# Two streams of a model tower share a pair of PSUM banks, with 64-row up-projections and a new instruction order

## The diff under test

The tokenizer's bank and D's bank become the two halves of one tensor `pTD`. The layer norms and fc1/fc2 of D, and the tokenizer, keep to their own half. The experts of D use both: a token half each for router and up-projection, which run as 64-row tiles on an unpadded 128 x 256 input `x6`; the down-projection goes into the second bank. So the experts of block b start after the tokenizer of block b + 4, and the tokenizer of block b + 5 starts after the experts of block b. In block 7 the experts alternate between `pTD` and `pA`; in block 6 they have one pair where they had a ring of two banks. The gates are spread into two banks and copied four experts at a time. The `ORDER` strings of all engines are new. Cut to its core:

```diff
-    if stage == "D" and row >= LAST - 1:
+    if stage == "D" and row == LAST:
         return (... ["up1_0", "up1_1", "mask1", "down1_0"] ...)
...
-        ylz = x6z = xz
+        ylz = xz
+        x6 = lnoD
...
-        pT, pA, pB, pC, pD = (... (("T", 1), ("A", 2), ("B", 2), ("C", 2), ("D", 1)))
+        pTD, pA, pB, pC = (... (("TD", 2), ("A", 2), ("B", 2), ("C", 2)))
+        pT, pD = pTD[:, 0:1, :], pTD[:, 1:2, :]
...
+        def moe_pair(b, e):
+            return pA if b == LAST and e % 2 else pTD
+
+        def mask_pair(b):
+            return pB if b == LAST else pTD
...
             def ln6_out(b):
-                for x_ in range(2):
-                    last = ts(x6z[half(x_), x_, :], lnoD[half(x_), :], w("g_m", half(x_)), w("be_m", half(x_)), ALU.mult, ALU.add)
-                last.then_inc(sem["x6_ready"], 1)
+                ts(x6[:, :], lnoD[:, :], w("g_m"), w("be_m"), ALU.mult, ALU.add).then_inc(sem["x6_ready"], 1)
...
             def tok(b):
+                if b >= 5:
+                    pe.wait_ge(sem["y1e"], nth("y1e", b - 5))
...
             def logit1(b):
                 pe.wait_ge(sem["x6_ready"], nth("x6_ready", b))
-                for t in range(NT):
-                    last = mm(pD[:, 0, E * t:E * t + E], x6z[:, t // 2, ...], w("wr1"), start=True, stop=True)
+                if b + 4 < NB:
+                    pe.wait_ge(sem["lnT_out"], nth("lnT_out", b + 4))
+                for t in range(2):
+                    for x_ in range(2):
+                        last = mm(pTD[:, x_, E * t:E * t + E], x6[half(x_), 128 * t:128 * t + 128], w("wr1", half(x_)), start=True, stop=True)
...
             def mask1(b):          # TensorE; ScalarE copies pair by pair: 2 x (128 x 1024) for 4 x (128 x 512)
-                for i in range(4):
+                for i in range(2):
...
-                    for e in range(2):
-                        last = mask_bc(1, 2 * i + e, banks[i % per][:, HALF * e:HALF * e + HALF])
+                    for e in range(4):
+                        last = mask_bc(1, 4 * i + e, pair[:, e // 2, HALF * (e % 2):HALF * (e % 2) + HALF])
...
             def up1(b, e):
-                ring = moe_banks(b)
+                pair, n = moe_pair(b, e), 2 if b == LAST else 1
...
-                mm(ring[e % len(ring)], w("w1_1", cols=(128 * e, 128 * e + 128)), x6z[:, :, :], start=True, stop=True).then_inc(sem["hid1_done"], 1)
+                for x_ in range(2):
+                    last = mm(pair[:, x_, 0:HALF], w("w1_1", half(x_), (128 * e, 128 * e + 128)), x6[half(x_), :], start=True, stop=True)
+                last.then_inc(sem["hid1_done"], 1)
...
             def down1(b, e):
-                    last = mm(bank[half(x_), 0:HALF], w("w2_1", ...), hidb[:, e % 2, ...], start=True, stop=True)
+                    last = mm(pair[half(x_), 1, 0:HALF], w("w2_1", ...), hidb[:, e % 2, ...], start=True, stop=True)
```

More of the change, by code:

```diff
@@ L72 @@
     "lg0_done": 1, "lg0_in": 1, "r0": 2 * NT + 8, "e0": 1, "mask0": 1, "mp0": 4, "mt0_done": 1, "mt0_in": 1, "mbc0_done": 2, "mbc0_in": 2,
-    "lg1_done": 1, "lg1_in": 1, "r1": 2 * NT + 8, "e1": 1, "mask1": 1, "mp1": 4, "mt1_done": 1, "mt1_in": 1, "mbc1_done": 4, "mbc1_in": 4,
+    "lg1_done": 1, "lg1_in": 1, "r1": 2 * NT + 8, "e1": 1, "mask1": 1, "mp1": 4, "mt1_done": 1, "mt1_in": 1, "mbc1_done": 2, "mbc1_in": 2,
     "hid0_done": 9, "gelu0": 18, "w2_0_done": 9, "y0": 9, "acc0": 8,
@@ L118 @@
     "PE": (
[L119 to L128, removed]
+        "TTTTTTTTTTTTATTTAATAATAATAATAATAAATAAAATTAAAATAAAAAAAAAAAAAAATATATATATBABTBTBTBBBBBTBBTBAABTBAABBABA"
@@ new lines @@
+        "ATBABBAABABABAABATABTACTCATCACACACCAAAAAAAAAAAAAAAATAAATBABTTBBTBBBTBTAABABAAABAABTAAAABAABAABABBABA"
+        "AAAAAAACCABCABCATBCTDBADAATDAADAAADABDABDATBDABCTDCBTDBDTBCDBCTBBBBACBAACCABATBAAABAABAAABAATBATATBA"
+        "BAAADADAAAAABDBDADADAADAAAAAADBADBCCDBADCCDABDACBDBDCBDCDBDBCDBCDBTDBTDBAADTBCDBAADCCTDBTBDAATADBADT"
+        "BADTAABDAABDAATADBABTBTABAAAAATADAADABDADBADAADADAAAAADABDABDABDABDCCDCCDBDCDCDCDBDBCDBCTDBADBATDBCD"
+        "BTADBADTADTBDACBDCTDBAATDBTDAADBAABAAABATBATBTABAAAAATADAADABDADBADAADADAAAAADABDABDABDABDCCDCCDBDCD"
@@ L129 @@
+        "CDCDBDBCDBCTDBADBATDBCDBTADBADTADTBDACBDCTDBAATDBTDAADBAABAAABATBATBTABAAAAATADAADABDADBADAADAADAAAA"
+        "ADABDABADBCDCBDCCDBDCDBCDBCDBDCADBCDBAADBDBDACBDAACCDBADABADABAADBADAABADBDADBADABADADAAAAAABDADBADA"
+        "ADADAAAAADBDABAADDBDCCDCBDCDBDCBDCBDCDBDBCBDBCDBBBDBCDBCCDBBDBBDBBBDBBDBBDBBDDDBDDDDDDDDDDDDDDDDCCDC"
+        "CDDCDCDCDDCDCDDCDCCDDDDDDDDDDDDDDDCDDDDCDDDDCDDDCDCDDDDDDDDDDDDDDDDDDDDDDDDDDDDDDDDD"
     ),
     "Activation": (
-        "TTTTTTAAAATTTTTAAAAAAATAAAAAAAAAAAAAAAAAABAATTBBBTBBTBTBBBBBBTBAAAAAAAAACATAAAAAACCAACCACAACACATTTTA"
@@ L132 @@
[L132 to L136, removed]
@@ L137 @@
-        "BDEBDDCBBDBCDBCBCCCBDBDBDCDCBBDBBEEEBDDEEDDDDEDEEDEEEDEEEDEEDDCDDCDCCCCDDDCDCDEEEEDDDEDEDDDEDEEEDEED"
-        "DEEEDDEDDDDDDDDDDDDDDDDDDDDD"
+        "TTTTTTAAAATTTTTTAAAAAAAAAAAAAAAAAAAAAAATTTBAATAATBBBBBBTBBBBBBBTCTAAACCACCAACACAACAAAAAAAAAAAAEAEEAE"
+        "TETBAATEAAEEBBEBTBBEBEEBEBBEAAAAAAAEAAEAAABAAABTADAAAAAAADBDTDBDTABCAAADTTBBCBBCBCCBCCCBBETEEEBAAAAA"
+        "AEAAAEAAADDBADEEEDAADAEAAEAEAAAEAEDBEEDBDBDAABDCAADDBBCTBDBCBCCBTDCTDCCDBTDTBEEDEEBBTAAAAAAEAEAAAEAA"
+        "EDBDADEAADADAAEEAAAEAAEDBEEEDBDABADAADCDDBBCTDBCBCCBDTBDTDDCBTCTDCBBEEEEBTAAAAAAEAAAEAEAAEDBDADEAADA"
@@ L139 @@
+        "DAAEEAAAEAAEDBEEEDBDABADAADCDDBBCTDBCBCCBDTBDTDDCBTCTDCBBEEEEBTAAAAAAEAAAEAEAAEDBDADEAADEADAAEAEAAAE"
+        "AEDBEEDBAADAABDDCBDBDCBBDCBCCBCDCCDBDDBEEEEDBAAAAAAEAAAAAADDBAEDEAAEDEADAAEAAAEAEADBEEEEDBDDBDBDCDBB"
+        "BCDBCBCCBCDBBDCCDBBDBBEEEDEBEDDEDDDEEDEEDEEDEEDEEDDDCDCCDDCCDCDCCDDDEEEDEDDEDEEDEEDEEDEEDEEDEDDDDDDD"
+        "DDDDDDDDDDDD"
     ),
     "DVE": (
-        "TTTTTTTTTTTTAAAATAAAAAATAAAAAAAAAAAAAAAAAAAATATTTTTTTTAAAAAAAABTBBBBBBBBBBBBBBTAAAABAAAAATBAAABAAATA"
-        "AABTBAAATTAAAABABTATTTBCTCCCCCCCCCCCCAATAAAACBAACCBBCBBBBBBBBBBBCCBCCAAACAAAAAAAAAACBAAACAAACBAAACAA"
@@ L143 @@
[L143 to L152, removed]
+        "TTTTTTTTTTTTAAAATAAAAAATAAAAAAAAATAAAATAAAATAAATTATTTTATAAATBAABBAABBBBBBBBBBBTBTTTTBAAATBAAABAAAATT"
@@ new lines @@
+        "TBAABAAAAAABAAABAAAAABTACCCCCCCCCCCCCCCCACACATACCCCABACAABBTCBBBBBBBBBBBTTTTCBCCCAAAACCAAAAATCBAAACA"
+        "AAAAATTBAAACAAAAACBCABCCCCCCCCCCTBCCBCTDDDAABDAABDATDDDCBAAABBDBBCCBDDBBBBBBBCBBCCCTAAAACAABATCCCAAC"
+        "AAACBTAAAAAAATTBAAAAAAATCACBCCCTTCDDDDDCCCCCDDDDDDBCCCCCCCDCCCCCCCCCCCADCBCACTDBACDACCABDABDAACBBDBB"
+        "CCBBBBBBBBDCBBCDCCTAAADDDAAACBTCCCCADAAACBAADADDDAAABAAATDAAATADDTAABATTCACBCCCCCTCCCTTCDDDDDCDDDDDD"
+        "CCBCCCCCDCCCCCCACDACBCACDACBCCDAATAACDBCCDCDBBBBCCBDBBBBBCBBDBCBCCTDAAADDAAAADTBAADCDDDBACCCCDAACADD"
@@ new lines @@
+        "AABAAATAAAABATTAAATTCACBCCCCCTCCCTTCDDDDDCDDDDDDCCBCCCCCDCCCCCCACDACBCACDACBCCDAATAACDBCCDCDBBBBCCBD"
+        "BBBBBCBBDBCBCCTDAAADDAAAADTBAADCDDDBACCCCDAACADDAABAAATAAAABATTAAATTCACBCCCCCTCCCTTCDDDDDCDDDDDDCCBC"
+        "CCCCCCDCCCCACACDACBACCCDABCAAADCCBDCBBDBBCBBBBBDBBBCCBABDCCCDCAAADAADDAAACBACCCCAACAAADBAAAADAAABADD"
+        "DAAACADCCBDDCDDDDDCCCCCDDDDDDCCBCCCCCCDCCCCCCCCDABCACCACADCCBDCDCCBDCBDCBBDBBCCBBBDBBBBBBCCBCCDDDBCB"
+        "BCCCCCDBBDBDDDBCCDCCDDCBCDDDDDDDDDDDCCCCCCCDCCCDCCCCCDCCCDCCCCCDCCCDCDCCDDCDCCDDCCCCDCDCCDDDCCCDDDDD"
@@ L153 @@
+        "DDDDDDDDDCCCCCCCDCCCDCCCCCDCCCDCCCCCDCCCDCCCCCDCDCCDCDDDDDDDDDDDDDDDDDDDDDDDDDDDDDDD"
     ),
     "Pool": (
[L155 to L158, removed]
+        "TTTTTTTTTTBBTBTBBTTBBBBBCCCCCBBTCCCCTBCBCBBCCCCCCTTBBDBBDBBCDTBBBTBCCCCCBCCCDCCCCCCDBCCTTDBDBDBBDCDD"
@@ L159 @@
+        "DBBDBTDBBCCTCCCCBCCCDCCCDCBCDBCCDTTDBBDCDDDBDBDBTBBCCTCCCCBCCCDCCCDCBCDBCCDTTDBBDCDDDBDBDBTBBCCTCCCC"
+        "BCCCCDCCCDBCCDBCDBBDDCDDDBBDBDCBCCCCBCCCDCCCCDBCCDCDCBDBDBBDCDDBBBBBDBBDCCBCCCCDCDCCCDCDCCCDCCDDDCDD"
+        "DCCCDCDCCCDCDCCCDCDCCCDCDDDDDDDDDDDD"
     ),
     "SP": (
-        "AAAACCCEEECCCCECACECAECECECECECECECECECEEAACCCEEECCCCECCECECECECECECECECECECEEAADCCCEEECCCCECCECECEC"
-        "ECECECECECECECEEAADCCCEEECCCCECCECECECECECECECECECECEEAADCCCEEECCCCECCECECECECECECECECECECEEAADCCCEE"
@@ L163 @@
-        "ECCCCECCECECECECECECECECECECEEDCCCEEECCCCECCECECECECECECECECECECEEDCCCEEECCCCECCECECECECECECECECECEC"
+        "AAAACCCEEEECCCCCCECECECECAEACECECECECECEEAACCCEEEECCCCCCECECECECECECECECECECEEAADCCCEEEECCCCCCECECEC"
+        "ECECECECECECECEEAADCCCEEEECCCCCCECECECECECECECECECECEEAADCCCEEEECCCCCCECECECECECECECECECECEEAADCCCEE"
+        "EECCCCCCECECECECECECECECECECEEDCCCEEEECCCCCCECECECECECECECECECECEEDCCCEEEECCCCCCECECECECECECECECECEC"
         "EEDD"
@@ L282, in build_tower @@
         outs = sb("outs", [128, 2, 128])
-        pT, pA, pB, pC, pD = (ctx.enter_context(nc.psum_tensor(f"p{c}", [128, k, 512], fp32)) for c, k in (("T", 1), ("A", 2), ("B", 2), ("C", 2), ("D", 1)))
+        pTD, pA, pB, pC = (ctx.enter_context(nc.psum_tensor(f"p{c}", [128, k, 512], fp32)) for c, k in (("TD", 2), ("A", 2), ("B", 2), ("C", 2)))
```

(70 more changed lines are left out.)

## What the kernel has to compute

```python
h = tok(x)                              # three table lookups, Gelu projections, fuse, layer norm
h = h + attention(layernorm(h))         # 4 heads of 16
h = h + experts_0(layernorm(h))         # shared + 8 private experts of 256, top 2 by softmax
h = h + mamba_and_ffn(layernorm(h))     # state-space scan, then y + gelu(fc2(gelu(fc1 y)))
h = h + experts_1(h)                    # the stage that is changed:

def experts_1(x):                       # E = 8, D = 64, H = 128, K = 2
    xn = layernorm(x) * gamma + beta
    logits = xn @ Wr + br
    top_vals, top_idx = top_k(logits, K)
    w_full = scatter(softmax(top_vals), top_idx)
    y = 0
    for e in range(E):
        h = gelu(xn @ W1[e] + b1[e])            # up-projection, 64 -> 128
        y = y + (h @ W2[e] + b2[e]) * w_full[..., e, None]
    return y
```

## Where the time went without the edit

| what | value |
|---|---|
| median of 3 runs | 997.19 us (990.79 to 998.39) |
| the profiled execution | 996.29 us, span 994.5 us |
| granted TensorE clock, mean of the span | 0.86 |
| TensorE matmul busy | 768.0 us (77%), 4876 instructions |
| VectorE busy | 644.2 us (65%) |
| ScalarE busy | 610.3 us (61%), of it 122 table loads of 1283 ns |
| GpSimd busy | 408.8 us (41%) |

### Profiler output for the unedited kernel

One profiled execution on the slowest core, in us unless ns is written; L12 is line 12 of the kernel. 1 busy time (PEld: TensorE's weight loads), 2 busy tenths in 40 slices (PEclk: granted clock), 3 DMA queues, 4 the chain that ended last, 5 costly groups with the idle time before them and its releaser, 6 DMA issues.

```text
span 994.5 us, 13681 instructions
## 1 busy us (share of the span) xinstructions
PE 768.0 (77%) x4876; PEld 369.8 (37%) x4896; DVE 644.2 (65%) x1428; ACT 610.3 (61%) x931; POOL 408.8 (41%) x372
## 2 busy tenths in 40 slices
PE   3478977769997789878977997699778866746656
PEld 1234533334552344433542444244334431322232
DVE  4162724894676867688787768886796478369421
ACT  1124556778567846885797578857786766446312
POOL 5202130365214743276257423751375158128302
PEclk9997988679997989997997999999899875956657
DMA  4111103650107620563068205810660075057000
GB/s 158 28 33 37 26 13 102 158 148 15 48 2 194 177 53 12 134 186 92 7 151 211 59 6 133 218 59 6 172 178 12 27 202 136 6 155 204 7 0 5
DMA packets 51572, 88.79 MB, mean 89 GB/s; under 512 B 10800, under 2 KB 14384, under 8 KB 51376
## 3 DMA queue, kind: packets, MB, share of 16 engines
q1 hardware_dynamic: 49968, 85.43, 31.8%
q0 software_dynamic: 1536, 2.49, 1.6%
HBM read 79.51 MB, written 8.39 MB: 88 GB/s over the span
## 4 chain that ended last, share of the span: by engine, by line
PE 48%; ACT 18%; DVE 15%; DMA 7%; issue 6%; POOL 3%; SPq 1%; another core or an unknown queue 1%; DVEq 0%; POOLq 0%; ACTq 0%
DMA dA<-d_scr 5%; ACT L505 5%; DVE hst L933 5%; PE pB L1225 5%; PE pB L1234 4%; PE pD L1301 4%; PE pC L1266 3%; ACT P L565 3%; PE pA L1106 2%; PE pD L1309 2%; ACT hid L572 2%; PE pA L1126 2%; ACT dA L634 2%; POOL ln_rs L448 2%; ACT hidb L652 1%
## 5 line engine op out<-in xcount | busy, mean ns | idle before, releaser
L483 POOL TENSOR_TENSOR hc<-hst,Cr 128x512 f32<-128x512 f32 x128 | 201.9, 1579 | 81.5 <-DVE hst L933 76.0
L505 ACT ACT_TABLE_LOAD x122 | 156.5, 1283 | 2.9 <-PEq L1408 0.7
L933 DVE TENSOR_TENSOR_SCAN hst<-dA,pC 128x512 f32<-128x512 f32 x128 | 154.9, 1212 | 3.5 <-ACT dA L634 2.1
L448 POOL TENSOR_TENSOR ln_rs<-ln_ve,neg_half 128x4 f32<-128x4 f32 x56 | 61.8, 1105 | 211.6 <-DVE ln_ve L706 182.2
L920 DVE TENSOR_TENSOR pC<-dX,Br 128x512 f32<-128x512 f32 x128 | 102.0, 800 | 13.9 <-DMA dX<-d_scr 10.8
L475 POOL TENSOR_TENSOR acc<-acc,ye 128x256 f32<-128x256 f32 x56 | 44.2, 789 | 158.6 <-DVE ye L877 157.9
L634 ACT ACTIVATE dA<-dA,a_neg 128x512 f32<-128x512 f32 x128 | 89.3, 717 | 26.6 <-DMA dA<-d_scr 26.1
L572 ACT ACTIVATE hid<-pB,wts 128x512 f32<-128x512 f32 x128 | 80.9, 683 | 37.5 <-PE pB L1225 37.2
L774 DVE TENSOR_REDUCE nmax<-pA 128x1 f32<-128x512 f32 x128 | 83.3, 684 | 28.6 <-PE pA L1106 28.2
L1234 PE MATMUL pB<-hid,wts 128*64 128x256 f32 x512 | 75.5, 418 | 25.5 <-ACT hid L572 25.4
L565 ACT ACTIVATE P<-pA 128x512 f32<-128x512 f32 x118 | 70.4, 597 | 39.6 <-PE pA L1126 27.3
(11 more groups left out here) (264 smaller groups left out, 1321.7 us busy)
## 6 DMA issues: line engine op xcount, KB each, us to landing
dA<-d_scr SPq DMA_DIRECT2D x128, 256.0 KB, 3.9
dX<-d_scr SPq DMA_DIRECT2D x128, 256.0 KB, 4.6
d_scr<-hc SPq DMA_DIRECT2D x16, 256.0 KB, 2.0
wts<-in_weights SPq DMA_DIRECT2D x1, 3184.0 KB, 10.0
qk_scr<-P SPq DMA_DIRECT2D x16, 192.0 KB, 2.7
...
```

Source lines behind the costliest of these rows:

```text
L448: g.tensor_tensor(ln_rs[:, n, :], ln_ve[:, n, :], neg_half[:, :], ALU.pow).then_inc(sem[side + "_rstd"], 1)
L483: g.tensor_tensor(hc[:, k, :], hst[:, k % 2, :], Cr[:, :], ALU.mult).then_inc(sem["hc_ready"], 1)
L505: nc.scalar.preload_act_table_set(name)
L933: v.tensor_tensor_scan(hst[:, k % 2, :], dA[:, k % RA, :], pC[:, k % 2, :], 0.0, ALU.mult, ALU.add).then_inc(sem["scanned"], 1)
```

## Expected

The prediction took a long chain crossing engines, TensorE its largest part at 48%, as the bound. It summed 997 - 22 (up-projections) - 2 (gate copies) + 3 (waits) to about 976 us, 8 times in 10 between 952 and 1000 us.

## On the chip

The edit cost 1.2% of the run time.

| | before | after |
|---|---|---|
| median | 997.71 us (19 runs) | 1008.79 us (19 runs) |
| ratio | | 1.0123, 95% interval 1.0098 to 1.0148 |
| profiled execution, its span | 996.29 us, 994.5 us | 1011.92 us, 1010.1 us |
| granted TensorE clock, mean of the span | 0.86 | 0.826 |

The account below looks back on a forecast made before the run.

Parts of the forecast that it names:

- the price of the order: New ORDER strings on all engines: said it may give or take more than the sum, with nothing charged for it.
- the cheaper up-projections: Last expert stage: 64-row tiles take about 39 us for 85 us, so 40 us on the chain shrink by about 22.
- the gate copies: Gates of the experts: four copies per token block become two larger ones, two handovers fewer; 2 us gained on the path.
- The size of the tiles: Last expert stage's up-projection in 64-row tiles: TensorE loses some 46 us of work, the time about 22 us.
- The way to the other side that was named: Tokenizer and experts waiting for each other: stalls of 4 us or more in each of eight blocks, about 1010 us; slower 0.18.

## Afterwards

### Why the prediction was wrong

The prediction was 976 us, faster by 2%; measured were 1008.79 us, ratio 1.0123 (1.0098 to 1.0148), outside its range of 952 to 1000 us.

**The main cause of the outcome is the new order.** Put by itself into the kernel before, which keeps its separate banks and its 128-row up-projections, it takes 1032.59 us for 996.07 us: 3.8% slower (interval 3.1% to 4.4%), 36 us, with the same matmul instructions. The 64-row tiles give 15 to 20 us of that back: with the router and the up-projections alone at 128 rows again, the changed kernel takes 1024.27 us. The shared banks and the larger gate copies lie between these two runs, and are a gain of 8 us by the medians and 5 us by the ratios, not clear of noise. By the medians 36.5 less 8.3 less 15.5 leaves 12.7 us, near the 11 to 12 us that were measured.

**The step that failed** is the price of the order. The prediction's sum was 997 us, less 22 for the cheaper up-projections, less 2 for the gate copies, plus 3. The 3 us were for the tokenizer and the experts waiting for each other and for the second bank lost in block 6; a tokenizer turn was held to be short against the 115 us of a block (the scans of successive blocks ended 87 to 125 us apart in the kernel before). Of the new order it said that it "may give or take more than that", and put it at nothing in the sum, without a reason. For what was charged no larger cost shows. With the new order and 128-row up-projections in both, the kernel with shared banks took 1024.27 us and the one with separate banks 1032.59 us, so the added waits and the lost bank show no cost of their own beside the larger gate copies; and leaving three tokenizers out saves 2.5 to 3.6 us in either order. But the order strings move the steps of every stream on every engine, and that had a price of 36 us. No row of before shows it, so the range should have been wider.

**The size of the tiles** was near. Forecast were 46 us less of up-projection work and 22 us less time. The rows shrank from 85.0 to 58.3 us against the kernel before, and from 89.5 to 58.3 us, 31 us, in the same order; the time shrank by 15 to 20 us. The forecast took 0.15 us for each instruction from the first expert stage, where eight follow each other; with four in a run the price is higher (0.70 us, 0.175 us each, at full clock), and it nearly doubles at half clock. The timeline of the changed kernel at full clock shows 0.70 us for an expert:

```profile
559.98 0.70 PE L1309 MATMUL pTD<-lnoD,wts 64*128 64x256 f32 x4
562.11 0.65 PE L1318 MATMUL pTD<-hidb,wts 128*64 128x256 f32 x4
564.55 0.70 PE L1309 MATMUL pTD<-lnoD,wts 64*128 64x256 f32 x4
```

The kernel before took 1.13 us there:

```profile
553.29 1.13 PE L1301 MATMUL pD<-xz,wts 128*128 128x512 f32 x2
...
558.60 1.13 PE L1301 MATMUL pD<-xz,wts 128*128 128x512 f32 x2
```

**What the clock took back** was not in the forecast. In the same order, the mean granted clock is 0.853 with 128-row up-projections and 0.826 with the tiles, and half of the tiles' 31 us is lost again on other matmuls (TensorE's total fell by 16.3 us): TensorE is busy at half clock for 264.9 us with the tiles, 233.5 us without. The new order had already brought that time up from 205.2 us in the kernel before to 236.6 us. It is plainest in the tail, where the experts of block 7 run alone. These are experts one after another in the kernel before (start us, us, what):

```profile
972.74 2.08 PE L1301 MATMUL pD<-xz,wts 128*128 128x512 f32 x2 [0.61 <-DVE yeb L976]
...
976.46 2.07 PE L1301 MATMUL pT<-xz,wts 128*128 128x512 f32 x2 [0.59 <-DVE yeb L976]
...
980.17 1.13 PE L1301 MATMUL pD<-xz,wts 128*128 128x512 f32 x2 [0.59 <-DVE yeb L976]
...
982.46 1.12 PE L1301 MATMUL pT<-xz,wts 128*128 128x512 f32 x2 [0.59 <-DVE yeb L976]
...
984.76 1.13 PE L1301 MATMUL pD<-xz,wts 128*128 128x512 f32 x2 [0.59 <-DVE yeb L976]
```

And in the changed kernel:

```profile
987.56 1.23 PE L1309 MATMUL pTD<-lnoD,wts 64*128 64x256 f32 x4 [0.85 <-DVE yeb L980]
...
990.42 1.23 PE L1309 MATMUL pA<-lnoD,wts 64*128 64x256 f32 x4 [0.58 <-DVE yeb L980]
...
993.29 1.22 PE L1309 MATMUL pTD<-lnoD,wts 64*128 64x256 f32 x4 [0.59 <-DVE yeb L980]
...
996.15 1.23 PE L1309 MATMUL pA<-lnoD,wts 64*128 64x256 f32 x4 [0.59 <-DVE yeb L980]
```

Before, the wide up-projections start at half clock, 2.08 us each and 3.7 us from one expert to the next; at 980 us the clock is back at full, they take 1.13 us, and an expert follows the other in 2.3 us. The tiled ones take 1.23 us each to the end, all at half clock, at 2.9 us an expert. With cheaper instructions at the lower clock the tail is no shorter: 68.3 us from the last scan to the end, 66.7 us before. The order doesn't explain this: in the same new order with 128-row up-projections, the tail is back at full clock too, from 1003 us on, with 1.13 us for an up-projection. The Trainium skill's page "TensorE: Matmul & The Clock Gate" (Part 1, "What's actually happening") says that the gate is set by how busy the array has been of late. The two tails agree with that as far as they go: 1.13 us at the end of the one, 1.23 us for less work at the end of the other.

**The way to the other side that was named**, tokenizer stalls of 4 us in each block, about 1010 us, hit the time and not the cause, which is luck. It had its share of a chance of 0.18. It counted a stall in each of eight blocks, where the new waits hold the experts of blocks 0 to 3 and the tokenizers of blocks 5 to 7. With the tokenizers of blocks 5 to 7 left out of both kernels, the changed one is still behind, by 11 us (1005.17 and 994.34 us).

**What stays open** is which part of the new order costs. By the traces the loss comes in jumps: against the kernel before, the order alone is level up to the scans of block 1, then loses 14 us in block 2, 17 to 18 us in block 4 and 9 us in block 6. In the stretch of block 4 it has 619 matmuls, 92.55 us of them at a granted clock of 0.89, where the kernel before has 545, 74.75 us at 0.96; in blocks 1 to 3 it has 1950 where that has 2010, in 348.4 us for 335.3 us. So it leaves matmuls for later and still takes longer over the blocks that it takes them from. ScalarE's share of the chain goes from 18% to 23%, without more work of its own, so steps that others wait for stand further back in its queue; that is a reading of the traces and was not tested. Moving steps by hand can't tell: with separate banks, making tokenizer and experts take turns in the order of before cost 89 us, and letting them overlap again in the new order cost 87 us more. These moves also raised ScalarE's table loads from 122 to 138 and from 120 to 144, at 1.28 us each. Leaving out the experts of blocks 0 to 3 in both orders was not tried. Nor was the order of before tried unaltered in the changed kernel: it lets a tokenizer and an expert stage interleave, which the new waits forbid.
